# Second layer's feed-forward products as three single-pass products of halves, with the weights split on chip

### What does this kernel compute?

```python
x = x + g_msa * _attention(_modulate(_layernorm(x), sh_msa, sc_msa), W_qkv, W_out, b_out)
x = x + g_mlp * _ff(_modulate(_layernorm(x), sh_mlp, sc_mlp), W1, b1, W2, b2)
# _ff: gelu(x @ W1 + b1, approximate=False) @ W2 + b2
# x (8, 256, 256), W1 (256, 1024), W2 (1024, 256), all float32, 16 heads of 64
```

### What does the change do?

The up products (x @ W1) and the down products of the second layer become three float32r products each, of high and low halves. Wherever there was one float32 product over a tile there are three. The halves are made on chip: those of W1 and W2 once (ScalarE rounds, VectorE subtracts, four pieces each, placed in passes 8 to 10), those of the normed tokens and of the gelu outputs in every pass (VectorE rounds, GpSimd subtracts). The second norm of the second layer moves to the start of step 5 on VectorE, ahead of that step's attention work; it stood near the step's end. Several tensors of the first layer move into a region that the new ones reuse, and W1 is loaded into the first layer's value tile once that is free.

```diff
@@ -265,6 +265,15 @@
                 return w[:, :, 0:2048].rearrange("p k (q c) -> p k q c", q=2)[:, :, :, at[0] * P:(at[0] + 1) * P]
             return w[:, at[1], 2048 + 512 * at[0]:2560 + 512 * at[0]]
 
+        def piece1(w, i):
+            return w[:, i // 2, 512 * (i % 2):512 * (i % 2) + 512]
+
+        def piece2(w, i):
+            return w[:, 2 * i:2 * i + 2, :].rearrange("p k n -> p (k n)")
+
+        piece1_at = {(NB, 6): [0], (NB, 7): [1], (NB + 1, 0): [2], (NB + 1, 1): [3]}
+        piece2_at = {(NB + 2, 1): [0, 1], (NB + 2, 2): [2, 3]}
+
         def unit_tiles(u):
 
             return qk1[:, u % 2, 0, :, :], qk1[:, u % 2, 1, :, :]
@@ -483,19 +492,29 @@
                     ins.then_inc(pj_full.sem, 1)
 
             def hidden(n, i):
-                L = n // NB
-                pe.wait_ge(ffn_in[L], 16 * (3 - 2 * L))
+                pe.wait_ge(ffn_in[0], 16 * 3)
                 pe.wait_ge(h2_ok.sem, h2_ok.at(n, 2))
-                if n >= NB and i == 0:
+                bank, full = claim(pe, "hid", n, i)
+                for j in range(2):
+                    c = (2 * (i // 2) + j) * P
+                    for k in range(FT):
+                        ins = mm(bank[:, j * NTOK:(j + 1) * NTOK], (w1[0], w3)[i % 2][:, k, c:c + P], h2[:, k, :], start=(k == 0), stop=(k == FT - 1))
+                ins.then_inc(full, 1)
+
+            def hidden_second(n, i):
+                if n == NB:
+                    pe.wait_ge(wl1_ok, 4)
+                pe.wait_ge(h2l_ok.sem, h2l_ok.at(n, 1))
+                if i == 0:
                     bank, full = R, hid_full.sem
                     pe.wait_ge(dng_ok.sem, dng_ok.at(n - 1, 1))
                 else:
                     bank, full = claim(pe, "hid", n, i)
-                ws, tile = ((w1[0], w3)[i % 2], 2 * (i // 2)) if L == 0 else (w1[1], 2 * i)
                 for j in range(2):
-                    c = (tile + j) * P
+                    c = (2 * i + j) * P
                     for k in range(FT):
-                        ins = mm(bank[:, j * NTOK:(j + 1) * NTOK], ws[:, k, c:c + P], h2[:, k, :], start=(k == 0), stop=(k == FT - 1))
+                        for e, (w, x) in enumerate([(w1_high, 0), (w1_low, 0), (w1_high, 1)]):
+                            ins = mm(bank[:, j * NTOK:(j + 1) * NTOK], w[:, k, c:c + P], h2x[:, x, k, :], start=(k + e == 0), stop=(k + e == FT + 1))
                 ins.then_inc(full, 1)
 
             def down_first(n):
@@ -508,11 +527,13 @@
 
             def down_second(n, t):
                 if t == 0:
-                    pe.wait_ge(w2_in, 16)
-                    pe.wait_ge(a_ok.sem, a_ok.at(n, 4))
+                    if n == NB:
+                        pe.wait_ge(wl2_ok, 4)
+                    pe.wait_ge(al_ok.sem, al_ok.at(n, 4))
                     pe.wait_ge(pjg_ok.sem, pjg_ok.at(min(n + 1, PASSES - 1), 1))
                 for k in range(HID[1]):
-                    ins = mm(R[:, t * D:(t + 1) * D], hact[:, k, t * P:(t + 1) * P], w2[1][:, k, :], start=(k == 0), stop=(k == HID[1] - 1))
+                    for e, (x, w) in enumerate([(hact_high, w2_high), (hact_low, w2_high), (hact_high, w2_low)]):
+                        ins = mm(R[:, t * D:(t + 1) * D], x[:, k, t * P:(t + 1) * P], w[:, k, :], start=(k + e == 0), stop=(k + e == HID[1] + 1))
                 if t == TT - 1:
                     ins.then_inc(dn_full.sem, 1)
 
@@ -611,8 +632,8 @@
                         for m in second(b):
                             if turns[-BANKS] == ("hid", m, 1):
                                 pass_over()
-                            hidden(m, 2 * u - 12)
-                            hidden(m, 2 * u - 11)
+                            hidden_second(m, 2 * u - 12)
+                            hidden_second(m, 2 * u - 11)
 
         @block.sync
         def _(sp):
@@ -653,7 +674,7 @@
             for n in range(1, PASSES + 2):
                 for m in passes(n - 1):
                     if m == NB:
-                        sp.wait_ge(a_ok.sem, a_ok.at(NB - 1, 3))
+                        sp.wait_ge(av_full.sem, av_full.at(NB - 1, 2))
                         sp.dma_start(w1[1], ins["W1"].rearrange("p (k n) -> p k n", k=FT)).then_inc(ffn_in[1], 16)
                     sp.wait_ge(dng_ok.sem, dng_ok.at(m, 0))
                     sp.wait_ge(x2b_ok.sem, x2b_ok.at(m, 0))
@@ -729,6 +750,14 @@
             def low_tokens(n):
                 pool.wait_ge(hh_ok.sem, hh_ok.at(n, 1))
                 g.tensor_tensor(hx[:, n % 2, 1, :, :], h[:, n % 2, :, :], hx[:, n % 2, 0, :, :].bitcast(F32), ALU.subtract).then_inc(hl_ok.sem, 1)
+
+            def low_tokens2(n):
+                pool.wait_ge(h2h_ok.sem, h2h_ok.at(n, 1))
+                g.tensor_tensor(h2x[:, 1, :, :], h2[:, :, :], h2x[:, 0, :, :].bitcast(F32), ALU.subtract).then_inc(h2l_ok.sem, 1)
+
+            def low_hidden(n, i):
+                pool.wait_ge(ah_ok.sem, ah_ok.at(n, i + 1))
+                g.tensor_tensor(hact_low[:, 2 * i:2 * i + 2, :], hact[:, 2 * i:2 * i + 2, :], hact_high[:, 2 * i:2 * i + 2, :].bitcast(F32), ALU.subtract).then_inc(al_ok.sem, 1)
 
             def low_heads(n, t):
 
@@ -769,6 +798,13 @@
                     if u == 7:
                         for m in first(d):
                             add_down(m)
+                    if u < 2:
+                        for m in second(d):
+                            low_hidden(m, 2 * u)
+                            low_hidden(m, 2 * u + 1)
+                    if u == 5:
+                        for m in second(b):
+                            low_tokens2(m)
 
         @block.scalar
         def _(act):
@@ -810,6 +846,14 @@
             def high_weights(i):
                 act.wait_ge(wqkv_in[1], 16)
                 a.copy(piece(w_high, i), piece(w_raw, i)).then_inc(wh_ok, 1)
+
+            def high_up(i):
+                act.wait_ge(ffn_in[1], 16)
+                a.copy(piece1(w1_high, i), piece1(w1[1], i)).then_inc(wh1_ok, 1)
+
+            def high_down(i):
+                act.wait_ge(w2_in, 16)
+                a.copy(piece2(w2_high, i), piece2(w2[1], i)).then_inc(wh2_ok, 1)
 
             def keep_values(n, i):
                 bank = filled(act, "v", n, i)
@@ -940,6 +984,10 @@
                                 gelu(m, i)
                     for i in piece_at.get((n, u), []):
                         high_weights(i)
+                    for i in piece1_at.get((n, u), []):
+                        high_up(i)
+                    for i in piece2_at.get((n, u), []):
+                        high_down(i)
 
         @block.vector
         def _(dve):
@@ -1120,6 +1168,22 @@
                 dve.wait_ge(wh_ok, i + 1)
                 v.tensor_tensor(piece(w_low, i), piece(w_raw, i), piece(w_high, i).bitcast(F32), ALU.subtract).then_inc(wl_ok, 1)
 
+            def low_up(i):
+                dve.wait_ge(wh1_ok, i + 1)
+                v.tensor_tensor(piece1(w1_low, i), piece1(w1[1], i), piece1(w1_high, i).bitcast(F32), ALU.subtract).then_inc(wl1_ok, 1)
+
+            def low_down(i):
+                dve.wait_ge(wh2_ok, i + 1)
+                v.tensor_tensor(piece2(w2_low, i), piece2(w2[1], i), piece2(w2_high, i).bitcast(F32), ALU.subtract).then_inc(wl2_ok, 1)
+
+            def high_tokens2(n):
+                dve.wait_ge(h2_ok.sem, h2_ok.at(n, 2))
+                v.tensor_copy(h2x[:, 0, :, :], h2[:, :, :]).then_inc(h2h_ok.sem, 1)
+
+            def high_hidden(n, i):
+                dve.wait_ge(a_ok.sem, a_ok.at(n, i + 1))
+                v.tensor_copy(hact_high[:, 2 * i:2 * i + 2, :], hact[:, 2 * i:2 * i + 2, :]).then_inc(ah_ok.sem, 1)
+
             def high_tokens(n):
                 dve.wait_ge(h_ok.sem, h_ok.at(n, 2))
                 v.tensor_copy(hx[:, n % 2, 0, :, :], h[:, n % 2, :, :]).then_inc(hh_ok.sem, 1)
@@ -1228,6 +1292,9 @@
                     if u == 3:
                         for m in second(b):
                             gate_projected(m)
+                    if u == 5:
+                        for m in second(b):
+                            norm2(m)
                     for m, w in unit_at(n, u + 1):
                         for m in second(m):
                             normalise_weights(m, w)
@@ -1284,7 +1351,7 @@
                         for m in passes(b):
                             norm2_stats(m)
                     if u == 5:
-                        for m in passes(b):
+                        for m in first(b):
                             norm2(m)
                         for m in first(f):
                             head_sums(m, 0)
@@ -1306,6 +1373,17 @@
 
                     for i in piece_at.get((n, u), []):
                         low_weights(i)
+                    for i in piece1_at.get((n, u), []):
+                        low_up(i)
+                    for i in piece2_at.get((n, u), []):
+                        low_down(i)
+                    if u < 2:
+                        for m in second(d):
```

(25 more changed lines are left out.)

### What did one profiled run look like?

How to read it: one execution, slowest core, us unless ns; L and a number is a source line. 1 busy time by engine, 2 the same in 40 slices (tenths; PEclk the granted TensorE clock), 3 DMA queues, 4 the chain that set the end, 5 groups by cost and what they waited for, 6 DMA issues and landing times.

```text
span 966.0 us, 18029 instructions
## 1 busy us (share of the span) xinstructions
PE 873.7 (90%) x6832; PEld 674.2 (70%) x6832; DVE 598.2 (62%) x1461; ACT 442.1 (46%) x1178; POOL 140.7 (15%) x137
## 2 busy tenths in 40 slices
PE   4747899999999997989998999999999999999886
PEld 1325566767677776767876787787777877877665
DVE  4685786868768562756665566565665665665510
ACT  2125344444443434454434654746456547464421
POOL 1221221112222010100100101011110010110111
PEclk8768899999999999989999999999999999999999
DMA  8240000000000000000000101001000010010100
GB/s 304 75 180 2 6 8 1 17 2 18 18 2 18 1 18 1 17 2 1 17 9 37 66 2 34 1 1 34 1 34 2 1 34 2 1 35 1 33 1 33
DMA packets 12549, 25.79 MB, mean 27 GB/s; under 512 B 2040, under 2 KB 7184, under 8 KB 11952
## 3 DMA queue, kind: packets, MB, share of 16 engines
q1 hardware_dynamic: 12464, 24.63, 7.4%
HBM read 22.46 MB, written 2.16 MB: 25 GB/s over the span
## 4 chain that ended last, share of the span: by engine, by line
PE 76%; DVE 10%; ACT 6%; issue 4%; POOLq 0%; DVEq 0%; POOL 0%; ACTq 0%
PE T L498 12%; PE T L343 8%; PE V L452 6%; PE T L366 6%; PE R L515 6%; PE R L481 6%; PE T L355 6%; PE T L506 4%; PE T L322 3%; PE V L435 3%; PE R L440 3%; PE T L385 3%; ACT pt L845 3%; PE T L396 2%; PE R L498 2%
## 5 line engine op out<-in xcount | busy, mean ns | idle before, releaser
L498 PE MATMUL T<-h,ffn 128*128 128x256 f32 x576 | 134.3, 386 | 2.3 <-ACT pt L845 1.9
L845 ACT ACTIVATE pt<-T,negb 128x256 f32<-128x256 f32 x256 | 118.1, 478 | 37.6 <-DVE negb L1094 37.5
L857 ACT COPY osb<-V 128x256 f32<-128x256 f32 x80 | 29.9, 373 | 210.4 <-PE V L452 170.9
L1116 DVE TENSOR_TENSOR qk<-T,qk 128x512 fp32r<-128x512 f32 x64 | 44.3, 692 | 128.0 <-ACT qk L808 128.0
L498 PEld LDWEIGHTS T<-h,ffn 128*128 128x128 f32 x576 | 108.3, 192 | 18.6 <-issue 3.2
L343 PE MATMUL T<-hx,w_high 128*128 128x256 f32 x512 | 108.3, 294 | 4.7 <-ACT pt L845 2.5
L1091 DVE TENSOR_REDUCE negm<-T 128x2 f32<-128x512 f32 x128 | 82.2, 683 | 25.8 <-PE T L355 25.8
L835 ACT ACTIVATE pt<-T 128x512 f32<-128x512 f32 x128 | 66.1, 603 | 69.6 <-PE T L419 69.6
L1085 DVE TENSOR_REDUCE nm<-T 128x2 f32<-128x512 f32 x128 | 79.1, 682 | 29.3 <-PE T L396 24.5
L1103 DVE TENSOR_SCALAR pt<-pt,rinv 128x256 f32<-128x256 f32 x256 | 88.7, 410 | 2.3
L343 PEld LDWEIGHTS T<-hx,w_high 128*128 128x128 f32 x512 | 84.7, 192 | 5.2 <-issue 5.0
(11 more groups left out here) (147 smaller groups left out, 1491.2 us busy)
## 6 DMA issues: line engine op xcount, KB each, us to landing
g<-gates SPq DMA_DIRECT2D x24, 256.0 KB, 3.3
w_raw<-in_W_qkv SPq DMA_DIRECT2D x1, 3072.0 KB, 9.9
X<-in_x SPq DMA_DIRECT2D x8, 256.0 KB, 10.2
ffn<-in_W SPq DMA_DIRECT2D x2, 1024.0 KB, 6.6
out<-X SPq DMA_DIRECT2D x8, 256.0 KB, 2.4
w_raw<-in_adaT SPq DMA_DIRECT2D x2, 768.0 KB, 6.3
w_raw<-in_W_mod SPq DMA_DIRECT2D x2, 768.0 KB, 9.6
wo<-in_W_out SPq DMA_DIRECT2D x1, 1024.0 KB, 12.1
```

Source lines behind the costliest of these rows:

```text
L498: ins = mm(bank[:, j * NTOK:(j + 1) * NTOK], ws[:, k, c:c + P], h2[:, k, :], start=(k == 0), stop=(k == FT - 1))
L845: ins = a.activation(weight(n, 2 * u + hh)[:, c], bank[:, c], ACT.Exp, bias=negb[:, u % 2, hh, t:t + 1], scale=SCALE[1], accum_out=rsum[:, ...
```

### How long did it take before?

| | us |
|---|---|
| time, median of 3 runs | 964.58 |
| profiled execution, its own time | 967.79 |
| its span | 966.0 |
| TensorE busy (90%) | 873.7 |
| TensorE weight loads (70%) | 674.2 |
| VectorE busy (62%) | 598.2 |
| ScalarE busy (46%) | 442.1 |
| GpSimd busy (15%) | 140.7 |
| plain down products of the second layer (L515), 256 instructions | 57.7 |
| plain up products (L498), 576 instructions, both layers | 134.3 |
| query and key products of halves (L343, high weights), 512 instructions | 108.3 |
| normalising of the weights on VectorE (L1103), 256 instructions, 0.41 each | 88.7 |

### What did the forecast say?

The prediction took TensorE to bound the second layer, but by little. From 965 us it took 2 for the images, added 1.5 for splitting the weights and took 4 for the tail: about 960, predicted as 959 us, range 945 to 969.

### Did it help?

New time over old: 1.0347, so slower.

The changed kernel takes 998.8 us (median of 4, 996.45 to 1000.58), the kernel before 964.84 us on the same chip: 1.0347 of it, 95% interval 1.0319 to 1.0376. The change costs 34 us.

What follows compares the result with a forecast made beforehand.

Steps and rivals of the forecast that it cites:

- Three halves products cost less TensorE time than one plain product: Second layer's down and up products: 0.38 us in place of 0.45 us each, saving some 2.4 us an image.
- VectorE's added work is paid in steps 1, 2 and 6: Second layer: two casts (0.84 us) lengthen step 1; normalising beside GpSimd costs about 0.8 us in step 6.
- Step 7 is set by ScalarE, so the shorter up products buy nothing there: Step 7: ScalarE's gelu and table loads set its length, so the up products' 0.6 us there gains nothing.
- Steps 3 to 5 keep 1.9 us an image: Second layer, steps 3 to 5: about 1.9 us of the saving expected for each image remains there.
- Splitting the weights costs 1.5 us, mostly in slack: Making the weights' halves: eight subtractions at 0.69 us, mostly in slack, add 1.5 us to the kernel.
- The tail gains 4 us: Kernel's end: last norm no longer behind the down gating, products shrink, against added cast and subtraction: about 4 us gained.
- The strongest way to slower, late VectorE work,: Steps 1, 2 and 6: late VectorE work costs 1.5 us more an image than estimated, giving 971 us; slower 0.21.
- an estimate of 0.3 gained: Second layer: net gain of 0.3 us an image after VectorE's and GpSimd's added work, 2 us in all.

### Why was the prediction wrong?

The prediction was 959 us (945 to 969), two in three for faster; the kernel took 998.8, 34 us more than before. The main cause of the slowdown is a meeting in time: the change's casts on VectorE release GpSimd's subtractions exactly when VectorE turns to normalising the attention weights (four scalings of 128x256 for each pair of heads), and every GpSimd pass of 1.3 us that then runs holds one of the four for its whole length. Shown: the same instructions with the casts, and so the subtractions, made just behind the normalising took 968.74 us, 30 us less (1.0022 of the kernel before in place of 1.0347). The second cause is a load: with only the roundings of W1 placed some steps later the kernel took 989.49 us, 9.3 us less (1.0239).

A pass over an image has eight steps, 0 to 7, one for each pair of heads; an image of the second layer took 64.50 us before and 68.66 after. The down products stand in steps 3 and 4, the up products in 6 and 7.

Point by point:

- **Three halves products cost less TensorE time than one plain product: right.** Step 4 shrank from 7.83 us to 7.25, with 0.12 us for each single-pass product of 256 columns, 0.36 for three, against 0.45 for a plain one. With its meetings moved away, the changed kernel ran an image in 63.25 us, against 64.50 before.
- **VectorE's added work is paid in steps 1, 2 and 6: right in kind, too small in size. This is the step that failed.** It gave about 0.8 us each to steps 1 and 6 and nothing to step 2: to step 1 the two casts' own time (0.84 us) without the two subtractions that they release, to step 6 one meeting like that of the kernel before (a set of four at 2.16 us). It set that against four times the mean instruction, 1.64 us; undisturbed sets took 1.14. Each GpSimd pass that runs beside the set holds one more scaling: in step 6 three passes stood there back to back (3.9 us), and the set took 4.25 us; in steps 1 and 2 two, and it took 2.99 and 2.97. Steps 6, 1 and 2 grew by 2.8, 1.5 and 0.5 us. "SBUF — State Buffer" of the Trainium skill (Who interferes with whom) states the rule: a VectorE instruction in a mode that uses both port pairs and GpSimd exclude each other for a whole instruction. The trace agrees: in step 6 three scalings took 1.38 us and each ended 0.15 us after a GpSimd pass, while with the casts moved the reductions from PSUM kept 1.28 us beside the same passes. The modes themselves are not in the trace.
- **The casts' own time is the smaller part.** With the casts cut to 4 columns and GpSimd's work whole the kernel took 991.5 us, 7 less; with GpSimd's subtractions cut and the casts whole, 963.79, 35 less. The move of the casts took their own time off the path ahead of the normalising as well; by the first of these runs that is some 7 or 8 of its 30 us at most.
- **Step 7 is set by ScalarE, so the shorter up products buy nothing there: wrong.** The 3.21 us cited for it were VectorE's wait; TensorE had no idle time above 0.15 us in that step of the kernel before. It grew by 1 us. VectorE's delay left TensorE idle for 3.26 us at the end of step 6, and the granted clock was 0.57 of full over the next 4 us (half speed is 1.2 GHz); the step took 8.85 us. Once the gap was gone it took 7.31, 0.6 less than the 7.89 before, so the shorter products did pay.
- **Steps 3 to 5 keep 1.9 us an image: nearly.** They kept 1.55, of which 0.88 in step 5 (9.07 to 8.19), where the second norm now comes first and TensorE's turns of the normed tokens no longer wait 1.29 us.
- **Splitting the weights costs 1.5 us, mostly in slack: wrong by some 10 us.** The instructions alone cost about 3.4 us: 2.4 for W2's pieces, in two steps without slack, and 1 for W1's in the run with these later. The larger part is one step of 17.47 us in place of 7.83. What was left out was when the operand arrives: ScalarE stood 12.15 us at the head of its queue for W1, whose load came behind a gate load in the DMA queue and was issued 5 us after ScalarE asked for it. TensorE lost 7.6 us waiting and 1.9 more at half clock after it.
- **The tail gains 4 us: half of it.** From the last projected gating to the end 2.2 us were won; the up and down products waited 2.9 and 3.4 us for casts and subtractions.
- **The strongest way to slower, late VectorE work, was named but priced at 971 us,** as 1.5 us an image beyond an estimate of 0.3 gained; an image lost 4.16, so it was 4.5 beyond. The load was in no branch of it. That the kernel with its casts moved came near the forecast (968.74) is no confirmation of its sum: the waits that it left out were taken away by the move.

A test by addition failed as first put: five more GpSimd subtractions an image in the kernel before (1.0 us each) cost only 2 us (968.88 against 966.78), where 15 were expected. The set of scalings in step 2 grew from 1.14 to 2.77 us and its step not at all, as the loop had that slack; and no added pass met the normalising of step 6. The change put casts ahead of the set and three passes beside it, and went past the slack. That account of the difference is argued from the traces; no run changed the slack alone.

Left open: with both causes removed the kernel took 966.49 us, the same as before within the noise (1.0006, 0.999 to 1.0022), where 958 were expected from their sum. So the two gains do not add up, and no run here shows the whole change faster than the kernel before. Its fastest run had 957.27, at a granted clock of 0.968; the others ran at 0.952 to 0.959, and no trace shows why.

### What carries over to other kernels?

When work is handed from VectorE to GpSimd, look at what VectorE does next: the hand-over starts both at the same moment. In this kernel it did well ahead of maxima that read PSUM and badly ahead of SBUF-to-SBUF scalings. Count all the passes that stand in GpSimd's queue then, not the new one alone. A cheap one-off instruction on an in-order engine is priced by when its operand lands: follow the load back through the DMA queue's own order. Where TensorE is 90% busy and other engines feed it in a loop, price a delay by what goes beyond the loop's slack, plus what the clock loses after the gap. An engine's wait in a trace says what that engine waited for, not what bounds the step: look for idle time on the engine that is the limit.

### What did the runs show of the hardware?

- Four VectorE scalings of 128x256 took 1.14 us alone, 2.97 to 2.99 beside two GpSimd passes of 1.3 us, 4.25 beside three. Each pass held one scaling: 1.38 us in place of 0.34, ending 0.15 us after the pass.
- A VectorE scaling of only 128x4 elements took 1.16 us in place of 0.17 when it met a GpSimd pass (kernel with the casts made behind the normalising, step 1), so here a tiny SBUF instruction in the loop was held as well:

```profile
757.29 1.16 DVE L1141 TENSOR_SCALAR negb<-negm 128x4 f32<-128x4 f32 x1
```

- TensorE's clock fell once after a shorter gap: in the changed kernel TensorE had been idle for 1.65 us until 776.28, and the granted clock was 0.97 from 776 to 778 us and 0.50, that is 1.2 of 2.4 GHz, from 778 to 780. After idle times of 1.64 and 1.63 us at the same place in two images before (until 638.85 and 707.52) it stayed at 1.00, so the gap alone does not decide it.

```profile
776.00:778.00 2.00, 1.72 (x20) 1.29 (x20) 1.97 (x5) 0.00 (x0) 1.41 (x2) 0.97 0.00 0
778.00:780.00 2.00, 2.00 (x11) 1.54 (x8) 2.00 (x5) 0.76 (x2) 1.26 (x1) 0.50 0.00 0
```
